# Redundant gathers on GpSimd and single-row loads on sync, in the stage of the second layer's keys

## What was changed

GpSimd issues, for the first 14 of its 23 blocks, each of the two gathers once more with fewer rows (127, 120, 112, 96, 64, 32 and 16, two blocks of each) into a buffer of its own, `aside`, which nothing reads, and after every second block it waits until the four extra gathers of the pair have landed. The sync engine, between the loads of the weights and the first save, reads four times 8 node numbers from `src_at` into registers, loads the 32 rows of `xt_dram` that they name, one DMA each, into `lone`, which nothing reads, and waits for all of them.

```diff
--- before.py
+++ after.py
@@ -1294,6 +1294,12 @@
         spread = sb("spread", [P, NB])
         root = sb("root", [P, NB])
         shift = sb("shift", [P, NB])
+        aside = sb("aside", [P, 2, 2, C])
+        short_in = sem("short_in")
+        lone = sb("lone", [P, C])
+        lone_in = sem("lone_in")
+        ROWS = 32
+        SHORT = (127, 120, 112, 96, 64, 32, 16)
         psT = c.enter_context(nc.psum_tensor("rr_psT", [P, 2, 512], F32))
         psK = c.enter_context(nc.psum_tensor("rr_psK", [P, 2, 512], F32))
         psC = c.enter_context(nc.psum_tensor("rr_psC", [P, 2, 512], F32))
@@ -1338,6 +1344,14 @@
                 def save(b, u):
                     sp.wait_ge(back, done(b))
                     sp.dma_start(k.x_dram[ds(b * P, P), :], xt[:, u % 2, :]).then_inc(saved[u % 2], 16)
+                with ExitStack() as held:
+                    for at in range(0, ROWS, 8):
+                        named = Ahead(sp, held, f"sp_r{at}_", k.src_at, at, 8, z.N - 1) if at == 0 else named
+                        named.load(at)
+                        for q in range(8):
+                            sp.dma_start(lone[at + q:at + q + 1, :], k.xt_dram[ds(named.at(q), 1), :]
+                                         ).then_inc(lone_in, 16)
+                    sp.wait_ge(lone_in, 16 * ROWS)
                 in_fours(sp, 0, NB, save)
                 sp.wait_ge(saved[0], 16 * ((NB + 1) // 2))
                 sp.wait_ge(saved[1], 16 * (NB // 2))
@@ -1349,9 +1363,16 @@
                     if i >= SLOTS:
                         p.wait_ge(mixed, i - SLOTS + 1)
                     for r in range(2):
+                        if i < 2 * len(SHORT):
+                            n = SHORT[i // 2]
+                            p.indirect_dma_start(aside[0:n, i % 2, r, :], None, k.yg_dram[1],
+                                                 bass.IndirectOffsetOnAxis(ap=pos_y[0:n, r, half + i:half + i + 1],
+                                                                           axis=0)).then_inc(short_in, 16)
                         p.indirect_dma_start(back_y[:, i % SLOTS, r, :], None, k.yg_dram[1],
                                              bass.IndirectOffsetOnAxis(ap=pos_y[:, r, half + i:half + i + 1], axis=0)
                                              ).then_inc(y_in[i % SLOTS], 16)
+                    if i < 2 * len(SHORT) and i % 2 == 1:
+                        p.wait_ge(short_in, 64 * (i // 2 + 1))
 
             @block.scalar
             def _(act):
```

## What the kernel has to compute

```python
k = jax.nn.elu(k) + 1.0
k_sum = k.sum(axis=2)
...
context = jnp.einsum('bhnd,bhne->bhde', k, v)
...
weight = jnp.einsum('rb,bio->rio', comp, basis)
out = jnp.einsum('nri,rio->no', agg, weight) + x @ root + bias
```

```python
y = y + y_e * w_full[..., e, None]
```

## Where the time went without the edit

| what | value |
|---|---|
| time, median of 2 | 6392.04 us (6389.6 to 6394.48) |
| span of the profiled execution | 6391.6 us |
| PE busy over the span | 4990.3 us (78%) |
| DVE busy over the span | 4147.2 us (65%) |
| POOL busy over the span | 3637.2 us (57%) |
| first instruction of the stage of keys, last of its gathers | 3039.0 us, 3104.5 us |
| first `psY` matmul of the stage behind | 3191.4 us |

### Its profile

The page is one execution under the profiler, slowest core; times in us unless marked ns, Lnnn a source line. Parts: engine busy times, 40 slices in busy tenths (PEclk is TensorE's granted clock), DMA queues, the critical chain, the costliest instruction groups (busy, mean ns, idle before and its releaser), DMA issues. The chain is left out here.

```text
span 6391.6 us, 105530 instructions
## 1 busy us (share of the span) xinstructions
PE 4990.3 (78%) x26690; PEld 3580.6 (56%) x26691; DVE 4147.2 (65%) x9620; ACT 1548.5 (24%) x3080; POOL 3637.2 (57%) x3844
## 2 busy tenths in 40 slices
PE   7957777777777775899799997777777777666694
PEld 5535555555555554898544444655555555555583
DVE  6338999999989997425740004777777777666454
ACT  2213333333333333454433330000000000000341
POOL 4457777777777773502200005777777777776524
PEclk9979999999898886899999998888888888888597
DMA  5334444444444443323344443333333333333344
GB/s 176 102 87 109 113 113 113 113 113 113 113 113 113 113 112 125 130 77 100 104 163 170 174 173 120 110 109 108 109 109 109 109 109 109 107 105 95 134 149 150
DMA packets 367332, 762.41 MB, mean 119 GB/s; under 512 B 92114, under 2 KB 232432, under 8 KB 354352
## 3 DMA queue, kind: packets, MB, share of 16 engines
q0 software_dynamic: 175104, 491.59, 27.2%
q1 hardware_dynamic: 185024, 262.86, 12.2%
q10 hardware_dynamic: 7056, 6.43, 0.3%
HBM read 562.75 MB, written 199.66 MB: 119 GB/s over the span
## 5 line engine op out<-in xcount | busy, mean ns | idle before, releaser
L900 POOL DMA_INDIRECT rg_ring<-y_dram,src_at x1612 | 1526.8, 947 | 1263.9 <-POOLq L938 773.2
L900 POOL DMA_INDIRECT ga_ring<-h_dram,src_at x1612 | 1530.3, 949 | 507.7 <-issue 469.4
L1748 PE MATMUL rg_psS<-rg_ring,rg_hot_w 128*128 x4000 | 1148.2, 451 | 398.3 <-SPq L876 303.3
L1748 PEld LDWEIGHTS rg_psS<-rg_ring,rg_hot_w 128*128 128x128 f32 x4000 | 901.6, 230 | 640.9 <-issue 477.8
L1074 PE MATMUL ga_psS<-ga_msg,ga_hot 128*128 128x280 f32 x4000 | 1189.9, 453 | 49.8 <-DVE ga_msg L1214 44.9
L1074 PEld LDWEIGHTS ga_psS<-ga_msg,ga_hot 128*128 128x128 f32 x4000 | 843.7, 219 | 319.3 <-DVE ga_msg L1214 102.6
L1865 DVE TENSOR_SCALAR rg_hot_t<-rg_psB,pair_node,place 128x1024 bf16<-128x1024 f32 x253 | 338.6, 1338 | 585.7 <-PE rg_psB L947 585.7
L1553 PE MATMUL rr_psY<-rr_wr,rr_xt 128*128 128x512 f32 x1568 | 676.0, 594 | 3.4 <-DMA rr_xt<-x_dram 3.4
L1214 DVE SCALAR_TENSOR_TENSOR ga_msg<-ga_psW,ga_ring 128x2112 f32<-128x2112 f32 x251 | 587.1, 2339 | 0.0
L1553 PEld LDWEIGHTS rr_psY<-rr_wr,rr_xt 128*128 128x128 f32 x1568 | 298.7, 191 | 378.7 <-issue 374.5
L2293 PE MATMUL f_psH<-f_xt,f_now 128*128 128x128 f32 x2688 | 350.0, 281 | 48.4 <-DVE f_now L2586 39.2
(11 more groups left out here) (403 smaller groups left out, 6752.8 us busy)
## 6 DMA issues: line engine op xcount, KB each, us to landing
y_dram<-rr_y SPq DMA_DIRECT2D x98, 1024.0 KB
f_x<-xg_dram SPq DMA_DIRECT2D x224, 128.0 KB
yg_dram<-f_work SPq DMA_DIRECT2D x224, 128.0 KB
ga_ring<-h_dram,src_at POOLq DMA_INDIRECT x1612
rg_ring<-y_dram,src_at POOLq DMA_INDIRECT x1612
rr_xt<-x_dram SPq DMA_DIRECT2D x98, 128.0 KB, 3.8
f_w<-L_ffn_W SPq DMA_DIRECT2D x16, 512.0 KB, 6.2
h_dram<-op_row SPq DMA_DIRECT2D x49, 136.0 KB, 2.1
```

What stands on the lines that cost most here:

```text
L900: p.indirect_dma_start(ring[:, (g % R) * G + j, :], None, table, bass.IndirectOffsetOnAxis(ap=rows[:, g * G + j:g * G + j + 1], axis=0)).t ...
L1748: o = pe.matmul(psS[:, u % 2, 0:C], hot_w[:, u % 2, j, :], rows[:, j, :], start=j == 0, stop=j == G - 1)
```

## Expected

The prediction took ScalarE's wait for sync's first save to bound the stage, with GpSimd's extra gathers mostly hidden behind that delay. It summed 16 + 3 = 19 us on 6392 to 6411 us, range 6399 to 6427.

## Measured

The kernel now needs 0.54% more time.

The kernel took 6427.35 us (median of 2, 6425.9 to 6428.8) against 6392.04 before: 35.3 us more, a ratio of 1.0054 with an interval of 1.0037 to 1.0070. The span of the profiled execution went from 6391.6 to 6427.0 us.

A forecast was written before the change was run, and what follows sets the result against it.

The forecast's parts named there:

- Within 2%: Whole kernel: the outcome class of a time within 2% of the kernel before, given a chance of 0.97.
- sync's 16 us: Stage of about 149 us: ScalarE freed 14 to 18 us later behind sync's single rows, entered as 16 us.
- the 3 us of GpSimd's on top of it: Same stage: the part of GpSimd's extra 57 us taken to show beyond sync's delay, 3 us.
- Sync's single rows hold back the first save: Stage's start: 32 single-row loads before the save free ScalarE at about 3072 to 3076 instead of 3057.95.
- where 17 had been put down: Sync's queue: issue of 32 single rows, 13 us at 0.42 each, plus 4 us estimated for register loads and the rest.
- each had been given 3: Sync's queue: landing of the singles and of the save behind them, near 3 us each by the gathers' median of 3.1.
- GpSimd has the fourteenth block gathered near 3127: GpSimd's chain: with extra gathers and waits, pairs of blocks take some 12.5 us, fourteenth block gathered near 3127.
- The seven waits, taken at 3.1 us each: GpSimd, for the extra gathers' landing: seven waits of about 3.1 us, 22 us if all show.
- The 16-row gathers, taken as possibly cheaper: GpSimd's extra gathers: fewer than 7 to 10 us show if short gathers are cheaper than 0.94 us.
- The fourteenth mix falls near 3117 to 3120 by sync's delay alone: VectorE's mixes: with sync's delay the fourteenth falls near 3117 to 3120, against its gather near 3127.
- at most 7 to 10 us of GpSimd's show: Fourteenth mix: of GpSimd's extra 57 us at most 7 to 10 show, fewer if short gathers are cheaper; 3 taken.
- The rival, a lower TensorE clock in the stage behind, near 6540 us: Matmul stage behind: longer idle time lowers TensorE's granted clock, about 6540 us; slower by over 2% given 0.02.

## Review

### Why the prediction was off by half, though its direction was right

The main cause of the 35.3 us is GpSimd. VectorE mixes the gathered expert outputs of 23 blocks into the rows, and before it waited for no gather. With 28 extra gathers GpSimd paces these mixes from the ninth on. A kernel with the extra gathers alone took 33.8 us more than before, and one with the 32 single rows alone 12.9 us more. The two do not add, since both push the same mixes back and the later one wins. The prediction said 19 us (6411), in a range of 6399 to 6427; the measured 6427.35 lies 0.35 us above its upper end. "Within 2%" held. Of its two terms, sync's 16 us measured 12.0 in the stage with the single rows alone, and the 3 us of GpSimd's on top of it measured 21.6.

- *Sync's single rows hold back the first save, and ScalarE is freed 14 to 18 us later, taken as 16.* In the changed kernel it was freed 17.6 us later, near the forecast, but only by two errors that cancel. With the single rows alone it was 11.6. The issue was sized well: the first register load and the 32 DMAs held sync for 17.9 us (1.07 and 16.83), where 17 had been put down. But the last single row landed 1.15 us after its issue and the save behind it 1.8, where each had been given 3. That the save landed so soon (in the kernel before, right behind the weight loads, it took 9.2) fits the DMA engines' mean busy share, which with the single rows alone had fallen from about all of them (1.05, 3056 to 3058) to 0.00 (3070 to 3072). The missing 6 us came from the other part of the change, to which the prediction gave no delay of sync's: beside the 127-row gathers sync needed 15.7 us to issue the weight loads, before 9.7, and with 128 rows instead of 127 it was 10.1.
- *GpSimd has the fourteenth block gathered near 3127.* The mix that this gather allows began at 3130.48 in a trace whose stage began 3.1 us later, which is 3127.4, so the time was right. The working was not. By its own terms a pair of blocks is eight gathers at 1.24 us and a wait of 3.1, which is 13.0 us and not 12.5, and leads to 3131. The seven waits, taken at 3.1 us each, show 11.2 us together in the idle time that the extra gathers' landing ended, of which 8.16 are the first, and the others 0.4 to 0.8 each. In their place the four 127-row gathers kept GpSimd 2.55 us each instead of 0.96, 6.4 us. The 16-row gathers, taken as possibly cheaper, mostly took 0.85 us instead of 0.96, so that rows hardly count.
- *The fourteenth mix falls near 3117 to 3120 by sync's delay alone, so at most 7 to 10 us of GpSimd's show; I take 3.* This is the step that failed. With the single rows alone the fourteenth mix came 69.0 us after the first load, which is 3108 on the clock of the kernel before. Half of the difference is sync's delay, 10.9 us at this mix instead of 14 to 18. The other half is the pace: the kernel before began that mix at 3097.15, 13 blocks of 2.4 us after the first mix at 3066.03, and the forecast less its own delay puts it at 3102 to 3103. GpSimd's chain of gathers allowed the mix only at 88.4 us. So 19.4 us of GpSimd's stood uncovered at that mix, and 21.6 at the stage's end (186.0 less 164.4), where 3 had been put down. The step from 7 to 10 down to 3 rested on cheaper short gathers, which saved 0.1 us each.
- *The rival, a lower TensorE clock in the stage behind, near 6540 us.* It did not come: the 1568 matmuls there have a median of 592 ns and 679.2 us from first to last start in both kernels.

The two prime row counts tried stand out. With 128 rows in place of 127 the kernel took 22.0 us more than before instead of 35.3, with 126 rows 26.8, with 113 rows 35.1. So the four 127-row gathers account for a quarter to over a third of the whole (in the traced stages 8.5 to 9.0 us of 33.6). Neither 127 nor 113 has a divisor from 2 to 16, while the eight other counts run (16 to 128) all have 14, 15 or 16 as one. The Trainium skill, page "DMA: Bandwidth & Descriptors", section "Why a DMA increments its semaphore by 16 and not by 1", has a rule for this: a DMA is spread over the largest number of engines, at most 16, that divides the slowest dimension of its source and of its destination, and it names 127 partitions as going to one engine. By that rule 126 go to 14 engines and 113 to one. The traces agree as far as they show it: 126 fast, 113 and 127 slow, and in the kernel with the order turned round a mean DMA share of 0.05 to 0.07 of 16 engines while the last 127-row gathers landed. Which engines moved the rows no trace here shows. The runs alone do not tell the divisor from evenness either, since every fast count was even.

Even without primes the stage stays 25 us longer, against 12.0 with the single rows alone, and the fourteenth mix came at 79.2 us instead of 69.0. Most of that is issue time: with 128 rows in place of 127 a pair of blocks took GpSimd 10.0 to 10.9 us from the second pair on, nearly all of it gathers of 0.85 to 0.99 us and the 0.30 to the next; between two pairs it was idle for 0.4 to 1.3 us. A kernel with the extra gathers and without their waits was not run.

### What to carry to other kernels

When two additions push the same consumer, work out for each alone when it lets a given step happen, both from one zero, and take the later one. The pace of the consumer when nothing holds it must be read from steps that did not wait, since it decides how much of the slower producer shows. A gather's row count is worth a look: 127 and 113 were slow here, and the counts with 14, 15 or 16 as a divisor were fast. Filling four gathers up from 127 rows to 128 made the kernel faster by 12 us in the median time (8.5 in the traced stage), and cutting them to 16 saved 0.1 us each.

### What the runs showed of the hardware that was not expected

- An indirect gather of 127 rows held GpSimd 2.55 us and one of 113 rows 2.38, while those of 128 to 16 rows mostly took 0.99 to 0.85 (a few up to 1.18). The gathers of 127 rows also delayed gathers issued after them: with the row counts in the opposite order a mix started 8.1 us after the issue of its last gather, where the median from issue to landing had been 3.1 us in the kernel before.
- They also slowed sync's loads from another queue: the issue of one 256 KB weight load went from 0.47 to 3.31 us, and was back at 0.47 with 128 rows instead of 127. With 127 rows the run moved 370469 packets, 94522 of them under 512 B; with 128 rows 368549 and 92602, so the four slow gathers have 1920 small packets more. The page of the whole change and that of the kernel with 128 rows:

```profile
DMA packets 370469, 764.80 MB, mean 119 GB/s; under 512 B 94522, under 2 KB 234936, under 8 KB 357488
```

```profile
DMA packets 368549, 764.78 MB, mean 119 GB/s; under 512 B 92602, under 2 KB 233016, under 8 KB 355568
```

- A single row of 1 KB costs sync 0.53 us of issue (16.83 over 32), though its DMA instruction shows 228 ns; with the registers' load ahead of it (1.07 us from the last weight load's issue to the first row's) and the landing of the last row behind it (1.15) the save was issued 19.05 us behind the last weight load's issue, where before it was 0.04.
- TensorE's granted clock fell in the stretch of late gathers. In the whole change PE did nothing from 3110 to 3112, and its clock was 0.50 from 3114 to 3126; the window from 3110 to 3130 has a mean of 0.66, where the same window of the kernel before had 1.00. At 2.4 GHz for 1.00, 0.50 is the 1.2 GHz level. What this cost in the stage was not measured by itself.

```profile
3110.00:3130.00 20.00, 13.63 (x40) 9.53 (x40) 9.40 (x28) 7.90 (x15) 14.81 (x17) 0.66 0.30 89
3114.00:3126.00 12.00, 8.32 (x21) 5.57 (x20) 5.62 (x19) 5.22 (x10) 9.02 (x10) 0.50 0.30 86
```
